# Four record buffers and one add of type counts per group in the edge stage of a graph network

### Which function is being tuned?

```python
# layer 0, N = 12500 nodes of 128 features, f_ij: 20 values per edge
h = x @ W_in2f
Wij = ssp(f_ij @ W_filt1 + b_filt1) @ W_filt2 + b_filt2
Wij = Wij * rcut_ij[:, None]
x_ij = h[idx_j] * Wij
agg = segment_sum(x_ij, idx_i, num_segments=n_atoms)      # idx_i = src, idx_j = dst
out = ssp(agg @ W_out1 + b_out1) @ W_out2 + b_out2
...
# layer 1
seg = tgt * R + edge_type                                  # R = 16
agg = segment_sum(x[src], seg, num_segments=N * R).reshape(N, R, d)
cnt = segment_sum(ones_like(edge_type), seg, num_segments=N * R).reshape(N, R, 1)
agg = agg / clip(cnt, 1.0, None)
out = einsum('nrd,rdo->no', agg, W_r) + x @ root_r + bias_r
```

### Which lines change?

- Records have four buffers in place of two, and each engine's loop iteration holds four groups in place of two. SyncE loads a group once the readers of the group four before have finished.
- The tiles `late`, `here`, `kind` and `srcs` are gone. ScalarE reads the scale of `hcut`, the source column and the row straight from the record buffer. VectorE writes the local index and the type straight into `loc` and `typ`, and builds the one-hots from there. ScalarE's copies to `late`, `srcs`, `loc` and `typ` fall away; its copy to `row` stays.
- TensorE first clears a window of 4 x 16 columns (one for each of four consecutive blocks) with a product of zeros, then accumulates the counts of the four tiles into the columns of their blocks, with offsets read from the tile map. VectorE adds the whole window, 128x64, to `counts` at the block of the first tile, in one add per group in place of four. `counts` is longer by three blocks.

```diff
 
         def clear_window(e, window):
 
-            return e.matmul(window, onesb[0:1, :], zerob[0:1, 0:window.shape[-1]], start=True, stop=False, skip_group_check=True)
+            zeros = zerob[0:1, 0:math.prod(window.shape[1:])]
+            return e.matmul(window, onesb[0:1, :], zeros, start=True, stop=False, skip_group_check=True)
...
-            rec = [sb(f"rec{h}", [P, G, REC], c=c) for h in range(2)]
-            stacks = [rec[h][:, :, 0:WORDS].bitcast(BF16) for h in range(2)]
-            late = [sb(f"late{h}", [P, G, AUX], c=c) for h in range(2)]
+            rec = [sb(f"rec{b}", [P, G, REC], c=c) for b in range(DEEP)]
+            stacks = [rec[b][:, :, 0:WORDS].bitcast(BF16) for b in range(DEEP)]
-            here = [sb(f"here{h}", [P, G], c=c) for h in range(2)]
-            kind = [sb(f"kind{h}", [P, G], c=c) for h in range(2)]
-            srcs = [sb(f"srcs{h}", [P, G, 1], c=c) for h in range(2)]
...
-            s_rec = [sem(f"records_loaded{h}", c) for h in range(2)]
+            s_rec = [sem(f"records_loaded{b}", c) for b in range(DEEP)]
             s_msg = [sem(f"messages_stored{h}", c) for h in range(2)]
-            s_loc, s_typ, s_key, s_late = sem("local_dst", c), sem("types", c), sem("src_keys", c), sem("late_fields", c)
...
+            def stored(i, b):
+
+                return (2 * i + b // 2) * (16 * G)
+
...
+                    def group(g, i, b):
+                        wait(e, s_fp, g - DEEP + 1)
+                        wait(e, s_key, g - DEEP + 1)
+                        wait(e, s_typ, g - DEEP + 1)
+                        wait(e, s_tab, g - DEEP + 1)
+                        wait(e, s_hc, g - DEEP + 1)
+                        wait(e, s_src, g - DEEP + 1)
                         first = tile_values(e, 32, g * G, E)
                         for k in range(G):
-                            e.dma_start(rec[h][:, k, :], recs[bass.ds(first[k], P), :]).then_inc(s_rec[h], 16)
-
-                    halves(e, HALF_T, group)
+                            e.dma_start(rec[b][:, k, :], recs[bass.ds(first[k], P), :]).then_inc(s_rec[b], 16)
+
+                    rounds(e, GROUPS, DEEP, group)
 
                 @block.vector
                 def _(e):
                     def step(last, this, coming):
                         if last:
-                            i0, h0 = last
-                            g0 = 2 * i0 + h0
-                            block16 = tile_values(e, 0, g0 * G, R * (NB - 1))
-
-                        def add_counts(k):
-                            if last:
-                                e.wait_ge(s_c, g0 + 1)
-                                wait(e, s_cadd, g0 * G + k)
-                                at = counts[:, bass.ds(block16[k], R)]
-                                e.tensor_tensor(at, at, ps_c[:, k, :], ALU.add).then_inc(s_cadd, 1)
+                            g0, i0, b0 = last
+                            h0 = b0 % 2
+                            (block16,) = tile_values(e, 0, g0 * G, R * (NB - 1), 1)
 
                         if coming:
-                            i1, h1 = coming
-                            e.wait_ge(s_rec[h1], (16 * G) * (i1 + 1))
-                            wait(e, s_tab, g1 - 1)
-                            e.tensor_tensor(here[h1][:, :], rec[h1][:, :, DST], blk_d[:, bass.ds(g1 * G, G)], ALU.subtract).then_inc(s_loc, 1)
-                            e.scalar_tensor_tensor(out=kind[h1][:, :], in0=rec[h1][:, :, SRC], scalar=-float(R),
-                                                   in1=rec[h1][:, :, ROW], op0=ALU.mult, op1=ALU.add).then_inc(s_typ, 1)
-                        add_counts(0)
+                            g1, i1, b1 = coming
+                            h1 = b1 % 2
+                            tiles = bass.ds(g1 * G, G)
+                            e.wait_ge(s_rec[b1], (16 * G) * (i1 + 1))
+                            e.tensor_tensor(loc[:, tiles], rec[b1][:, :, DST], blk_d[:, tiles], ALU.subtract).then_inc(s_loc, 1)
+                            e.scalar_tensor_tensor(out=typ[:, tiles], in0=rec[b1][:, :, SRC], scalar=-float(R),
+                                                   in1=rec[b1][:, :, ROW], op0=ALU.mult, op1=ALU.add).then_inc(s_typ, 1)
+                        if last:
+                            e.wait_ge(s_c, g0 + 1)
+                            wait(e, s_cadd, g0)
+                            there = counts[:, bass.ds(block16, G * R)]
+                            e.tensor_tensor(there.rearrange("p (b r) -> p b r", r=R), there.rearrange("p (b r) -> p b r", r=R), sums, ALU.add)\
+                             .then_inc(s_cadd, 1)
                         if coming:
                             wait(e, s_c, g1 - 1)
                             e.wait_ge(s_loc, g1 + 1)
 
-                            e.scalar_tensor_tensor(out=skey[h1][:, :], in0=here[h1][:, :], scalar=float(P),
-                                                   in1=rec[h1][:, :, SBLK], op0=ALU.is_lt, op1=ALU.mult).then_inc(s_key, 1)
-                            e.tensor_tensor(node[h1][:, :, :], over_groups(iota[:, 0:P], P), over_width(here[h1][:, :], P),
+                            e.scalar_tensor_tensor(out=skey[h1][:, :], in0=loc[:, tiles], scalar=float(P),
+                                                   in1=rec[b1][:, :, SBLK], op0=ALU.is_lt, op1=ALU.mult).then_inc(s_key, 1)
+                            e.tensor_tensor(node[h1][:, :, :], over_groups(iota[:, 0:P], P), over_width(loc[:, tiles], P),
                                             ALU.is_equal).then_inc(s_node, 1)
-                        add_counts(1)
                         if this:
-                            i, h = this
-                            g = 2 * i + h
+                            g, i, b = this
+                            h = b % 2
                             wait(e, s_red, g)
                             e.wait_ge(s_before, 2 * g + 1)
                             e.tensor_tensor(rank[:, 0:RG, :], ranks[:, :, :], hot[h][:, 0:RG, :], ALU.mult).then_inc(s_read, 1)
-                        add_counts(2)
                         if last:
                             e.wait_ge(s_wp, g0 + 1)
                             e.wait_ge(s_hc, g0 + 1)
-                            wait(e, s_msg[h0], i0 * (16 * G))
+                            wait(e, s_msg[h0], stored(i0, b0))
                             e.tensor_tensor(msg[h0][:, :, 0:P], ps_w[:, :, :], hcut[h0][:, :, :], ALU.mult).then_inc(s_m, 1)
-                        add_counts(3)
                         if last:
                             e.wait_ge(s_red, g0 + 1)
...
-                            e.tensor_tensor(hott[h1][:, :, :], over_groups(iota[:, 0:R], R), over_width(kind[h1][:, :], R),
+                            e.tensor_tensor(hott[h1][:, :, :], over_groups(iota[:, 0:R], R), over_width(typ[:, tiles], R),
                                             ALU.is_equal).then_inc(s_hott, 1)
...
                         if this:
-                            i, h = this
-                            g = 2 * i + h
+                            g, i, b = this
+                            h = b % 2
                             e.wait_ge(s_vp, g + 1)
                             wait(e, s_filt, g - 1)
                             e.activation(soft[h][:, :], ps_v[h][:, :], ACT.Abs).then_inc(s_abs, 1)
                         if coming:
-                            i1, h1 = coming
-                            g1 = 2 * i1 + h1
-                            wait(e, s_srcs, g1 - 1)
-                            wait(e, s_hc, g1 - 1)
-                            e.wait_ge(s_rec[h1], (16 * G) * (i1 + 1))
-                            e.activation(late[h1][:, :, :], rec[h1][:, :, WORDS:REC], ACT.Copy).then_inc(s_late, 1)
...
                             e.activation(soft[h][:, :], soft[h][:, :], ACT.Exp, scale=-1.0).then_inc(s_exp, 1)
@@ -980,53 +977,43 @@
                             e.wait_ge(s_exp, g + 1)
                             e.activation(soft[h][:, :], soft[h][:, :], ACT.Ln, scale=0.5, bias=half[:, 0:1]).then_inc(s_log, 1)
                         if this:
-                            e.wait_ge(s_late, g + 1)
-                            wait(e, s_src, g - 1)
-                            e.activation(srcs[h][:, :, :], late[h][:, :, SRC - WORDS:SRC - WORDS + 1], ACT.Copy)\
-                             .then_inc(s_srcs, 1)
                             e.wait_ge(s_g, g + 1)
                             wait(e, s_m, g - 1)
                             for k in range(G):
-                                                   scale=late[h][:, k, CUT - WORDS:CUT - WORDS + 1])
+                                                   scale=rec[b][:, k, CUT:CUT + 1])
                             ins.then_inc(s_hc, 1)
                         if last:
-                            i0, h0 = last
-                            g0 = 2 * i0 + h0
-                            e.wait_ge(s_srcs, g0 + 1)
```

(62 more changed lines are left out.)

1 line of the change is left out of this document (removed).

### Where does the old version spend its time?

The page is one execution under the profiler, slowest core; times in us unless marked ns, Lnnn a source line. Parts: engine busy times, 40 slices in busy tenths (PEclk is TensorE's granted clock), DMA queues, the critical chain, the costliest instruction groups (busy, mean ns, idle before and its releaser), DMA issues. The chain is left out here.

```text
span 11740.4 us, 249594 instructions
## 1 busy us (share of the span) xinstructions
PE 7423.4 (63%) x41916; PEld 5387.3 (46%) x41917; DVE 6808.4 (58%) x20561; ACT 3928.2 (33%) x12334; POOL 6886.3 (59%) x7052
## 2 busy tenths in 40 slices
PE   0005989888889888777777766676666544444443
PEld 0004767776667633555555543444444333333333
DVE  7726777777779854666666653444444344444443
ACT  0155888888830033333333332222222200000000
POOL 0002777777730001777777766777777667777775
PEclk9999898999989989777777777667777755555555
DMA  0163333333347655344444354444444521111115
GB/s 15 49 195 83 75 75 75 75 76 75 75 101 188 153 195 201 97 98 97 98 97 97 97 87 99 101 101 102 100 102 101 89 53 52 52 51 52 52 52 81
DMA packets 1057683, 1090.20 MB, mean 93 GB/s; under 512 B 470848, under 2 KB 814249, under 8 KB 1044836
## 3 DMA queue, kind: packets, MB, share of 16 engines
q0 software_dynamic: 225280, 456.18, 19.4%
q1 hardware_dynamic: 705635, 575.33, 16.2%
q10 hardware_dynamic: 126720, 58.18, 2.0%
HBM read 567.09 MB, written 528.35 MB: 93 GB/s over the span
## 5 line engine op out<-in xcount | busy, mean ns | idle before, releaser
L1641 POOL DMA_INDIRECT got<-relation_products,idx x5280 | 5139.4, 973 | 3153.3 <-issue 1541.4
L1747 PE MATMUL ps_a<-hotw,got 128*128 128x128 f32 x10560 | 2390.0, 397 | 2825.8 <-DMA got<-relation_products,idx 2764.2
L1747 PEld LDWEIGHTS ps_a<-hotw,got 128*128 128x128 f32 x10560 | 2048.0, 289 | 3540.3 <-issue 1779.0
L1088 POOL DMA_INDIRECT messages_by_src_block<-msg,pos x1760 | 1743.7, 991 | 1630.6 <-ACT msg L998 1066.2
L1111 DVE TENSOR_TENSOR acc<-acc,ps_a 128x128 f32 x3520 | 1010.0, 287 | 2006.2 <-PE ps_a L1747 1594.9
L1738 PE MATMUL ps_y<-wl,hT 128*128 x1760 | 1407.3, 893 | 0.0
L1111 DVE TENSOR_TENSOR acc_odd<-acc_odd,ps_a 128x128 f32 x1760 | 505.0, 287 | 1253.5 <-PE ps_a L1747 953.2
L1655 DVE TENSOR_SCALAR hotw<-iota,loc,wgt 128x128 f32<-128x128 f32 x3520 | 1004.7, 357 | 183.3 <-issue 170.5
L1613 ACT ACTIVATE idx<-row 128x4 int32 (+1 forms) x1320 | 270.9, 205 | 2359.1 <-DMA got<-relation_products,idx 2329.3
L1602 ACT ACTIVATE yst<-ps_y 128x512 f32<-128x512 f32 x880 | 525.4, 597 | 501.3 <-issue 376.1
L1055 PE MATMUL ps_g<-hf,nodeT 128*128 x5280 | 654.8, 238 | 0.0
(11 more groups left out here) (234 smaller groups left out, 12505.7 us busy)
## 6 DMA issues: line engine op xcount, KB each, us to landing
relation_products<-yst SPq DMA_DIRECT2D x880, 256.0 KB
relation_products<-yst SPq DMA_DIRECT2D x100, 1024.0 KB, 3.9
got<-relation_products,idx POOLq DMA_INDIRECT x5280, 2.5
rec<-edges_by_dst_block SPq DMA_DIRECT2D x1760, 33.5 KB
msg<-messages_by_src_block SPq DMA_DIRECT2D x880, 64.5 KB, 2.0
msg<-messages_by_src_block ACTq DMA_DIRECT2D x880, 64.5 KB, 2.0
edges_by_dst_block<-rec SPq DMA_DIRECT2D x103, 536.0 KB, 3.5
messages_by_src_block<-msg,pos POOLq DMA_INDIRECT x1760
```

The source lines that it names most:

```text
L1088: e.indirect_dma_start(out=msgs, out_offset=bass.IndirectOffsetOnAxis(ap=pos[h][:, k:k + 1], axis=0), in_=msg[h][:, k, :], in_offset=None, ...
L1641: e.indirect_dma_start(out=got[h][:, k, :], out_offset=None, in_=yrows, in_offset=bass.IndirectOffsetOnAxis(ap=idx[h][:, k:k + 1], axis=0) ...
L1747: mm = e.matmul(ps_a[h][:, k, :], got[h][:, k, :], hotw[h][:, k, :], start=True, stop=True)
```

### How long did it take before?

| | |
|---|---|
| median of three runs | 11715.76 us (11712.03 to 11723.79) |
| profiled execution, its own time | 11742.2 us |
| span of the profiled execution | 11740.4 us |
| TensorE, busy in the span | 7423.4 us (63%) |
| VectorE | 6808.4 us (58%) |
| ScalarE | 3928.2 us (33%) |
| GpSimd | 6886.3 us (59%) |
| GpSimd, indirect stores of messages (edge stage) | 1760 of 991 ns mean |

### What happened to the run time?

The kernel needs nearly the same time, 0.33% more.

The changed kernel takes 11762.28 us (11747.27 to 11783.86) against 11726.39 us (11712.03 to 11732.69) of the kernel before in the same comparison: ratio 1.0033, 95% interval 1.0021 to 1.0044. It is slower by 0.3%. VectorE and ScalarE lost the work that the change takes from them, and still the message stores take longer.

The account below looks back on a forecast made before the run. The prediction took GpSimd's indirect stores to bound the edge stage, at 2244 us of 2310 us. Of the 66 us excess it counted 8 us as won, which gave 11708 us, range 11655 to 11740.

Parts of the forecast that it names:

- What bounds the stage: Edge stage: GpSimd's 1760 indirect stores bound it, 972 ns each plus 0.30 us pause, 2244 us of its 2310 us.
- 66 us on top of that pace: GpSimd's excess, 2310 - 2244 us, from slightly stretched stores and a few long pauses; 8 us of it counted as won.
- the 211 and 405 us that the prediction added up: Edge stage: three VectorE count adds per group removed, 211 us, and four small ScalarE copies removed, 405 us.
- None of it lies on GpSimd's path; the stores stay as many and as long: Edge stage: work removed from VectorE and ScalarE does not hold GpSimd up; only its 66 us excess can be won.
- something that slack might lower: GpSimd's slightly stretched stores, part of its 66 us excess; slack and half as many loop turns were to take 8 us.
- the direction that the prediction named: TensorE's register loads and clearing product could push its turn past GpSimd's, making the edge stage slower; chance 0.09 for over 0.2%.
- a term of its sum that was too small: TensorE per group: clearing product and four register loads use 0.2 to 0.3 us of 0.57 us free.
- the strongest way to the other side: TensorE's turn passes GpSimd's by 0.1 us per group: 44 us over 440 groups, 11760 us.

### Why was the prediction wrong?

The forecast was 11708 us, between 11655 and 11740, most likely no change, with a chance of 0.09 for slower by over 0.2%. Measured were 11762.28 us, ratio 1.0033 (1.0021 to 1.0044) to the kernel before, above the range. The forecast started from 11715.76 us for the kernel before, and the comparison has 11726.39 us for it; those 11 us are no part of the loss.

**What bounds the stage: right.** The prediction read GpSimd's 1760 indirect stores as the bound, 972 ns each with 0.30 us between two, and 66 us on top of that pace. In each of the eleven kernels profiled the stretch from the first store to the last is 2247 to 2249 us plus what pauses and lengthened stores add. Work taken off VectorE and ScalarE bought nothing, as forecast: with all of the change but the new counting and the new moment of the record loads, the kernel took 0.9994 (0.9985 to 1.0003) of before. The work was less than the 211 and 405 us that the prediction added up, 121 and 140 us of busy time in a window of 2310 us; this size mattered to nothing.

**"None of it lies on GpSimd's path; the stores stay as many and as long": this step failed.** It followed the work that the change removes and not the waits that it moves. Reading the source field in place makes ScalarE's source column of the message the last reader of a record buffer. SyncE, which was released by VectorE's source keys, TensorE's transposes and ScalarE's early copy, now waits for that column (1058.7 us of waits in 423 times). Four buffers do not take this away: SyncE loads as far ahead as it may, so each load starts when the last reader frees a buffer, however many there are. The column is written some 1.8 us before a group's first store (median), and the four loads of a group go out from 1.2 us before that store to 0.7 us after it. 71% of the record packets start in the first 1.8 us after the store, against 5% before, which is when the last store of the previous group is on its way. That one lands 0.16 us later: 1.56 us after its instruction's end and not 1.40. VectorE's message product is released by this landing, so the row of VectorE instructions behind it slides along, and the one-hot of source blocks in it comes to lie over the start of a later store of GpSimd, mostly the third of a group.

**Main cause of the measured outcome: the moment of the record loads.** By lengthened stores is meant the time of all stores above 972 ns each: 30.7 us before, 47.4 us after. With one wait added that holds SyncE's loads back in the kernel before, and nothing else of the change, the time is 1.0040 (1.0026 to 1.0054) of before, the last store of a group lands after 1.57 us, and the stores are lengthened by 62.3 us. With the source field copied aside again in the changed kernel, so that the loads go back to their old moment, the time is 0.9998 (0.9988 to 1.0007), the landing 1.42 us and the lengthened stores 32.4 us; the two waits of SyncE that this edit adds left the time at 1.0035 (1.0021 to 1.0049) when they were put in alone. With the old counting restored instead and the loads left at the new moment it stays at 1.0031 (1.0019 to 1.0044).

The new counting is the second cause, and the time of a whole execution does not rank the two. With the loads left at the new moment and the counts put to fixed columns, the time came back as well, to 0.9995 (0.9986 to 1.0004), though the stores were lengthened by 58.2 us and the last one came 18.5 us later than before: in that profile the stages behind the stores take 33 us less than before, a gain that the changed kernel has too (see "Open"). The ranking comes from the stretch of the stores. The new load moment adds 36.0 us to it in the kernel before (2310.2 to 2346.2) and 38.7 us in the changed kernel with the old counting (2319.6 with the source kept aside, 2358.3 without); column offsets in registers add 26.6 us (2340.4 to 2367.0).

**How a later one-hot lengthens a store.** The prediction had the mean of 991 ns beside the median of 972 ns and took the difference for something that slack might lower. It goes with what VectorE does when a store begins. One pair of a one-hot and the store behind it lies 0.51 us apart, another 0.10 us. First the pair in the kernel before, then the one in the changed kernel with the old counting:

```profile
2018.53 0.56 DVE L927 TENSOR_TENSOR hot<-iota,skey 128x392 bf16<-128x392 f32 x1
...
2019.04 1.03 POOL L1088 DMA_INDIRECT messages_by_src_block<-msg,pos  x1 [0.30 <-issue]
```

```profile
2032.99 0.56 DVE L932 TENSOR_TENSOR hot<-iota,skey 128x392 bf16<-128x392 f32 x1
2033.09 1.30 POOL L1079 DMA_INDIRECT messages_by_src_block<-msg,pos  x1 [0.30 <-DVE pos L925]
```

Over the kernel before and the changed one, stores that begin 0.1 us behind the start of this one-hot are 320 ns longer than the median, 0.2 us behind it about 220 ns, 0.3 us behind it 115 to 135 ns, 0.5 us behind it 13 to 18 ns. The one-hot takes 0.56 us, so the loss is the larger the more of it is left when the store begins. Stores that begin during the product of the ranks or of the message, which have an input in PSUM, are not lengthened (30 and 374 stores in the kernel before, 86 and 248 after, in the mean within 1 ns of the median). With the position conversion moved ahead of the message product the stores stayed lengthened, by 53.3 us, so the conversion is not what lengthens them. The stores that begin during this one-hot also carry the whole growth: they are 15.5 us over the median in all in the kernel before, 33.2 us in the changed one, 48.6 us with the loads held back in the kernel before, 12.5 us with the source kept aside. Those that begin during the source keys or the one-hot of destination nodes, which read SBUF alone too, have 14.0, 14.0, 12.9 and 20.4 us. No run moved a one-hot by itself; that it is the one-hot is read from this dependence. The Trainium skill, page "SBUF — State Buffer", section "Who interferes with whom", has a rule for it: a VectorE instruction with two inputs in SBUF contends with a GpSimd instruction that reads SBUF. By that rule the one-hots (index row and keys, both in SBUF) contend and the rank and message products do not; the trace agrees, with the 320 ns and the 1 ns above. The same section infers that such instructions leave the writing of DMA descriptors alone; here the indirect stores did grow, and they also read their row indices from SBUF, so this trace does not set the two against each other.

**The new counting: the direction that the prediction named, and a term of its sum that was too small.** The prediction gave TensorE 0.57 us of free time per group (2060.0 us busy of 2310) and expected 0.2 to 0.3 us of it to be used. In its place the runs showed 0.87 us of elapsed time, a part of it idle. From the start of the last ranking product to the start of the next job, the turning of the one-hots (`ps_n`), with the count products between them, TensorE takes 0.23 us in the kernel before, 1.10 us in the changed one and 0.38 us in the changed one with fixed columns (medians over the groups at full clock). First the kernel before, then the changed one:

```profile
2706.65 0.21 PE L468 MATMUL ranks<-hot,onesb 128*128 128x98 bf16 x1
...
2706.87 0.38 PE L1070 MATMUL ps_n<-identb,node 128*128 128x128 bf16 x4
```

```profile
2704.56 0.21 PE L471 MATMUL ranks<-hot,onesb 128*128 128x98 bf16 x1
...
2705.68 0.38 PE L1060 MATMUL ps_n<-identb,node 128*128 128x128 bf16 x4
```

This does not hold up every group, as the strongest way to the other side had it (0.1 us in each of 440 groups, 44 us, 11760 us). That its 11760 us lies so near the measured 11762.28 us is luck: the larger part of the loss has another cause, and this one works by another route. In all eleven traces, every pause beyond the usual ones ends within 6 us of the end of a stretch in which the granted clock of TensorE is 0.50 (1.2 GHz). There the message's chain falls behind. Such a stretch in the changed kernel, as a window, and then its timeline:

```profile
2740.00:2746.40 6.40, 6.40 (x43) 5.14 (x44) 3.97 (x13) 3.60 (x9) 4.78 (x5) 0.50 0.27 66
```

```profile
2741.29 2.08 PE L1022 MATMUL ps_w<-wf,filt 128*128 128x128 f32 x8
2743.53 0.69 DVE L918 TENSOR_TENSOR msg<-ps_w,hcut 128x512 f32<-128x512 f32 x1 [2.31 <-PE ps_w L1022]
2745.60 1.14 ACT L983 ACTIVATE hcut<-ps_g,rec 128x128 f32<-128x128 f32 x4 [0.57 <-PE ps_g L1042]
2746.61 0.23 ACT L990 ACTIVATE msg<-rec 128x4 f32<-128x4 f32 x1
2747.64 0.97 POOL L1078 DMA_INDIRECT messages_by_src_block<-msg,pos  x1 [1.65 <-issue]
```

The eight filter products take 2.08 us (1.16 at full clock), VectorE waits 2.31 us for them, the scaling and the source column come late, and GpSimd pauses 1.65 us. Both kernels have about a hundred such stretches and a mean granted clock of 0.91; before, the pauses they leave add up to 7.7 us, after to 46.0 us. With the new counting alone in the kernel before they are 33.3 us and the time is 1.0009 (1.0000 to 1.0018) of before. With fixed columns and no register loads in the changed kernel they are 8.9 us, clearing product included, and the four count products take 0.26 us and not 0.52. Set against the time at the low clock, which differs from execution to execution, the picture is the same in all eleven traces: these pauses are 10 to 13% of it in the five kernels with offsets in registers and 2 to 3% in the six without. So the cost is in the offsets loaded to registers and the addresses made from them; which of the two, no run parts, since no run had the loads alone. The slack was taken as an average, and is needed where the clock is low and just behind.

**The sum.** The last store comes 40.1 us later: 16.6 us earlier start, 56.7 us longer stretch. Taking the load moment back takes 30.5 us off the stretch, 15.0 us of it lengthened stores and 16.1 us pauses, and the new counting leaves most of the other 26.3. The 16.1 us need not all be due to the load moment, as the profiled execution with the source kept aside also spent less time at the low clock (343 us against 433). The first store's earlier start was not foreseen, and is won ahead of the stage: SyncE's first record load goes out at 1033.8 us and not at 1048.8. The first store starts at 1050.6 to 1055.5 us in every kernel with the longer `counts` and at 1067.2 to 1069.0 in those without. What about that tensor or those programs does it, no run isolates.

**Open.** Why record packets make the last store land later was seen only as a change of time (the packets of the stores take 183 and 184 ns in the mean, before and after, so it is not that each takes longer). Open too is a gain behind the stores. In the profiles of the five kernels that have both four buffers and the window add, the stages behind the stores take 8324 to 8340 us, in the other six 8359 to 8372. Most of the difference, 20 to 40 us, arises between some 1270 and 3660 us behind the last store, while one-hots are built from `loc`; no run tells why. The medians show part of it: they lie under what the end of the stores says by 28 us with fixed columns, 18 us with two more waits, 16 us with the source kept aside, 12 us with the positions first, and 4 us in the changed kernel itself. Each kernel was profiled in one execution, so how the 36 us between the two medians are made up from the 40.1 us of the stores and the stages behind them is not known to the microsecond.

### What carries over to other kernels?

When a buffer is read in place and not copied out early, its last reader moves, and with it the moment of the next load; more buffers give room but leave that moment where the last reader puts it. Look in the trace at which wait releases the loading queue, and what else is in flight then, before counting the copies saved as free.

Where one engine issues indirect DMAs back to back at a fixed pace, read its mean against its median: here the difference was another engine's instructions lying over its starts, and a change of phase moved it. And judge the slack of TensorE in the stretches of low granted clock and just behind them, not from the average.

### What did the runs show of the hardware?

- An indirect store of GpSimd that begins 0.1 us into a VectorE one-hot with two SBUF operands (0.56 us long) takes 1.29 us in the mean and not 0.97, one that begins 0.5 us into it 0.99 us; beside a VectorE product with one operand in PSUM it takes 0.97.
- With record loads of 33.5 KB per tile in flight, the last store of a group landed 0.16 to 0.20 us later (1.40 to 1.56 and 1.60 us).
- GpSimd pauses some 2 us on every 112th store, 15 times in a stage, in all eleven kernels (23.5 to 24 us in all in the five kernels with the old load moment, 26 to 27.5 us in the six with the new one).
- Four 128x16 products with column offsets in registers take 0.52 us, with fixed offsets 0.26 us, at full clock; with the register loads ahead of them, TensorE's pass through the counting takes 1.10 us and not 0.38.
